# Token numbers in fp16, and one small operation moved, in a fused attention, scan and expert kernel

## The diff under test

The row of token numbers, which GpSimd writes and VectorE compares, is held in fp16 instead of fp32 (numbers up to 1,023). `mean_over_deviation(3, 1)`, a 128x4 operation that ScalarE's `silu(z)` of the second half waits for, stands in VectorE's program between the two gatings of the first half instead of behind both.

```diff
-        token = part(xin[:, 0, 0, 0:1], (1, TOK))
+        token = part(xin[:, 0, 0, 0:1], (1, TOK // 2)).bitcast(F16)
...
             gated(0, 0)
+            mean_over_deviation(3, 1)
             gated(0, 1)
-            mean_over_deviation(3, 1)
             gated(1, 0)
             gated(1, 1)
```

## The computation

```python
x = x + tanh(g_xattn[0]) * attention(layernorm(x), ctx)
x = x + tanh(g_ffn[0]) * ternary_ffn(layernorm(x))
x = x + tanh(g_xattn[1]) * selective_scan(ctx, z=layernorm(x))   # y * silu(z)
x = x + tanh(g_ffn[1]) * moe(layernorm(x))

def moe(x):          # 64 experts of 256 -> 96 -> 256, top 8
    probs = softmax(x @ router); topw, topi = top_k(probs, 8); topw /= topw.sum()
    xe = tokens of each expert, at most 128
    ye = (silu(xe @ gate[e]) * (xe @ up[e])) @ down[e]
    out[token] += ye * topw
```

## Where the time went without the edit

| | |
|---|---|
| median of 3 runs | 419.31 us (418.42 to 420.87) |
| profiled execution | 418.04 us, span 416.3 us |
| busy over the span: TensorE, VectorE, ScalarE, GpSimd | 83%, 75%, 63%, 67% |
| 262 to 400 us: busy TensorE, VectorE, GpSimd | 134.9, 68.9, 110.4 us of 138 |
| 262 to 400 us: TensorE's waits for `ssm<-routed,idx` (gathers) | 2.6 us, 4 times |
| multiplication in fp16 (L1701, 128x3072) at 239.94 | 1.76 us |
| gather at 240.12, beside it | 2.39 us |

### Its profile

How to read it: one execution, slowest core, us unless ns; L and a number is a source line. 1 busy time by engine, 2 the same in 40 slices (tenths; PEclk the granted TensorE clock), 3 DMA queues, 4 the chain that set the end, 5 groups by cost and what they waited for, 6 DMA issues and landing times.

```text
span 416.3 us, 7203 instructions
## 1 busy us (share of the span) xinstructions
PE 346.2 (83%) x2010; PEld 252.7 (61%) x2019; DVE 312.0 (75%) x696; ACT 263.1 (63%) x530; POOL 280.6 (67%) x228
## 2 busy tenths in 40 slices
PE   3945964699789889989985189999999999999990
PEld 2431652255346345545674178889988798998870
DVE  2999899989999999899889946555454535354555
ACT  0899999999978887797274344454445454445410
POOL 4200025699998999999623578878787887877740
PEclk9995895699999999999999579999999999999996
DMA  8930503569999999899101339888988888874567
GB/s 226 374 120 0 158 8 101 189 222 296 276 302 302 286 306 305 283 309 293 68 2 40 107 108 212 222 211 237 217 210 219 206 219 198 218 151 96 88 107 245
DMA packets 63482, 80.52 MB, mean 193 GB/s; under 512 B 7058, under 2 KB 43714, under 8 KB 63458
## 3 DMA queue, kind: packets, MB, share of 16 engines
q1 hardware_dynamic: 53456, 64.43, 49.6%
q0 software_dynamic: 8832, 15.74, 18.7%
q10 hardware_dynamic: 1170, 0.08, 0.3%
HBM read 70.13 MB, written 10.09 MB: 193 GB/s over the span
## 4 chain that ended last, share of the span: by engine, by line
PE 32%; POOL 18%; ACT 14%; DVE 14%; DMA 12%; issue 7%; SPq 2%; DVEq 0%; POOLq 0%; ACTq 0%
PE bank L1303 10%; POOL ssm L590 9%; PE bank L1341 8%; PE bank L1296 5%; DMA ssm<-routed,idx 5%; PE bank L1283 3%; DMA arena<-in_L_ffn_w_gate_up 3%; DVE bank L1540 2%; DVE ssm L1545 2%; POOL ffn L609 2%; POOL sums L676 2%; POOL ssm L595 2%; DMA ssm<-bc_rows 2%; DMA du<-sums 2%; ACT ssm L751 1%
## 5 line engine op out<-in xcount | busy, mean ns | idle before, releaser
L665 POOL DMA_INDIRECT ssm<-routed,idx x64 | 66.0, 1031 | 21.8 <-issue 13.7
L1545 DVE TENSOR_TENSOR_SCAN ssm<-ssm,bank 128x512 f32<-128x512 f32 x64 | 78.1, 1221 | 3.3 <-issue 1.0
L590 POOL TENSOR_TENSOR ssm<-ssm,bc_buf 128x1024 f32<-128x1024 f32 x31 | 73.0, 2356 | 7.3 <-DVE ssm L1545 3.4
L676 POOL DMA_INDIRECT sums<-ssm,idx x40 | 67.1, 1677 | 13.4 <-issue 9.8
L1770 DVE SCALAR_TENSOR_TENSOR ssm<-ssm,bank 128x96 f32<-128x96 f32 x64 | 20.0, 312 | 73.7 <-ACT ssm L964 73.6
L1303 PE MATMUL bank<-ssm,wguT 128*128 128x256 bf16 x576 | 72.4, 272 | 0.0
L1303 PEld LDWEIGHTS bank<-ssm,wguT 128*128 128x128 bf16 x576 | 56.1, 97 | 11.9 <-DVE ssm L1762 0.3
L964 ACT ACTIVATE ssm<-bank 128x96 f32<-128x96 f32 x64 | 16.0, 250 | 73.8 <-PE bank L1341 73.8
L1094 PE MATMUL bank<-ssm,ident 128*128 128x512 f32 x98 | 48.2, 605 | 8.1 <-POOL ssm L590 5.0
L1341 PE MATMUL bank<-arena,ssm 128*128 (+1 forms) x256 | 53.3, 331 | 1.6 <-ACT ssm L947 1.1
L1148 PE MATMUL bank<-xs,wguT 128*128 128x512 bf16 x185 | 45.2, 393 | 5.3 <-POOL xs L574 4.6
(11 more groups left out here) (227 smaller groups left out, 685.3 us busy)
## 6 DMA issues: line engine op xcount, KB each, us to landing
bc_buf<-bc_rows SPq DMA_DIRECT2D x32, 512.0 KB, 4.5
ssm<-bc_rows SPq DMA_DIRECT2D x22, 512.0 KB, 5.4
arena<-in_L_ffn_gate_proj SPq DMA_DIRECT2D x32, 192.0 KB
arena<-in_L_ffn_up_proj SPq DMA_DIRECT2D x32, 192.0 KB
arena<-in_L_ffn_down_proj SPq DMA_DIRECT2D x32, 192.0 KB
B_last<-bc_rows SPq DMA_DIRECT2D x10, 512.0 KB, 5.5
sums<-zero_f SPq DMA_DIRECT2D x1, 2304.0 KB, 14.0
arena<-in_L_ffn_w_gate_up SPq DMA_DIRECT2D x1, 2048.0 KB, 11.5
```

The source lines that it names most:

```text
L590: pool.tensor_tensor(prod[:, a:b, :], hs[:, a:b, :], C_buf[:, a:b, :], ALU.mult).then_inc(s.prod_ok, 1)
L665: pool.indirect_dma_start(out=xe[:, k, :], out_offset=None, in_=routed, in_offset=bass.IndirectOffsetOnAxis(ap=idx2[:, k, 0:1], axis=0)).t ...
L676: pool.indirect_dma_start(out=sums, out_offset=bass.IndirectOffsetOnAxis(ap=idx2[:, k, 1:2], axis=0), in_=ye[:, k, :], in_offset=None, com ...
L1545: dve.tensor_tensor_scan(hs[:, k % 4, :], dA[:, k % 3, :], x[:, :], 0.0, ALU.mult, ALU.add).then_inc(s.scan_ok, 1)
```

## Measured

The kernel needs nearly the same time, 0.35% less.

The changed kernel takes 417.87 us (415.66 to 420.11, 20 runs) against 419.08 us (417.31 to 421.54, 20 runs): ratio 0.9965, 95% interval 0.9948 to 0.9982. Its profiled execution took 419.97 us, with a span of 418.2 us. That is longer than the span shown for the kernel before, because in this execution the stages ahead of the router step ended some 4 us later: the first update of `x` began at 210.0 us, not at 205.8. The change does not touch those stages. So spans are compared here from the first gather on. From the first gather to the last GpSimd took 151.3 us, before 153.8. Of the 2.4 us that the end came sooner, TensorE's waits make up 1.4; the rest is not put down to one wait.

What follows compares the result with a forecast made beforehand. In the expert stage GpSimd and TensorE were taken to run level. About 2 us gained on GpSimd counted as 1.6 us, VectorE's own time and the move as zero: forecast 417.7 us, range 416.0 to 419.8.

Steps and rivals of the forecast that it cites:

- GpSimd decides when tokens land, and TensorE sets the pace otherwise: Expert stage, 262 to 400 us: TensorE busy 134.9 of 138 us; GpSimd starts each gather or scatter 0.30 us after the last.
- The copies of the next index: Expert stage: the copy of the next gather's index, behind the comparison on VectorE, would come sooner; no size given.
- The comparison would fall from 0.75 to 0.42 us: VectorE's comparison of token numbers, 24 times, 1,024 elements: 0.33 us less each with 16 bits, 8 us in all.
- VectorE's time by itself is worth nothing: Expert stage: VectorE's 8 us alone would bring nothing, as it waits for ScalarE about half of the stage.
- GpSimd would gain about 2 us: Expert stage: gathers and scatters held up about 4.9 us would shrink with the comparison, by 0.33 / 0.75.
- the excess: Time of 33 scatters and 51 gathers above about 1.60 and 0.97 us undisturbed: about 4.9 us over the stretch.
- The strongest way to the other side: Expert stage: fp16 comparisons hold GpSimd up 8 us against 4.9, kernel 422.5 us; chance of any slower result 0.08.
- the 0.8: GpSimd's holding up per us of VectorE's fp16 multiplication, from a gather of 2.39 us beside 1.76 us of it.
- The move was counted as zero: Router step: second half's activations about 0.3 us sooner, first half's second gating and TensorE's logits about 0.4 us later.
- The whole gain: Whole kernel: 1.6 us counted, of at most the 3.1 us that TensorE stands in the expert stage.

## Review

### Why the prediction was right, and where its terms were off

The main cause is the shorter comparison of token numbers. It holds up GpSimd, which runs beside VectorE and issues gathers and scatters without rest, for less time, so gathered tokens land sooner and TensorE waits less for them. Against the kernel before, the fp16 numbers alone gave a ratio of 0.993 (0.990 to 0.9959); the moved operation alone gave 1.0034 (1.0002 to 1.0066). The forecast was 417.7 us; the kernel takes 417.87 us.

- **GpSimd decides when tokens land, and TensorE sets the pace otherwise.** This held. In the expert stage every gather and scatter begins 0.30 us after the end of the one before in both kernels, and from the first gather to the last GpSimd takes 151.3 us in place of 153.8. The copies of the next index, which the prediction saw coming sooner, were in time in both, so they gave nothing. TensorE's waits for gathered tokens in the expert stage fell from 2.6 to 1.2 us, and from the first gather to the end the span is 177.8 us (177.4 in another execution) in place of 180.2.
- **The comparison would fall from 0.75 to 0.42 us.** It fell to 0.49 us. The estimate carried a shorter comparison in 16 bits (0.25 us for 384 elements) over to 1,024 elements and added 0.17 us for them; the measured step is 0.24 us, and why is not shown. VectorE gained 24 x 0.26, or 6.3 us, and not 8. Beside the measured 0.264 us: the Trainium skill, page "VectorE: DVE Perf Modes", section on the perf-mode tier table, lists `tensor_scalar` on 2,048 elements at 1,227 ns in fp32 and 693 ns in bf16, from which one estimates 267 ns for half as many. The trace agrees, with fp16 read and bf16 written.
- **VectorE's time by itself is worth nothing.** Shown: 42 reductions of 0.74 us, added to the changed kernel where VectorE has least to do, left its ratio to the kernel before at 0.9935 (0.9902 to 0.9967).
- **GpSimd would gain about 2 us.** It gained 2.5 us: above an undisturbed 1.60 us for a scatter and 0.95 us for a gather, the sum over the stage fell from 5.9 to 3.4 us. That the size came so close is in part luck. The prediction let the excess shrink in proportion to the comparison. In the timelines it hangs on what VectorE runs when a GpSimd instruction begins or would end; put down to those operations, the comparisons' part fell from about 3.8 to 0.5 us, and that of the split of `ye`, whose operations now fell there more often, rose from about 0.4 to 1.1 us. The other way round, 42 added comparisons in fp32 of the same 0.75 us raised that sum from 3.4 to 8.4 us, TensorE's waits for gathers from 1.2 to 3.8 us and the time to 423.29 us, a ratio of 1.0099 to the kernel before. The same time on VectorE with reductions did nothing, so the operation matters and not its length alone. The Trainium skill, page "GPSIMD Engine Reference", section Specifications, says that GpSimd shares its interfaces to SBUF, the on-chip memory, with VectorE and meets contention with instructions in a 2-port performance mode or with two SBUF inputs. These runs agree for the fp32 comparison (about 0.12 us of holding up each) and for the reduction (none), and a gather that began inside a subtraction of two tensors took 1.09 us, not 0.99.
- **The strongest way to the other side, the fp16 comparison holding GpSimd up for 0.8 us per us of it, did not come as a sum, though while it lasts it holds GpSimd up as hard.** A scatter that began with 0.20 us of the fp16 comparison left was longer by 0.09 us, one that began with 0.45 us of the fp32 comparison left by 0.33: in both, what was left less about 0.12 us. The gather beside the fp16 multiplication, from which the 0.8 was read, fits: it began with 1.58 us of it left and was longer by 1.44. What the rival had wrong is that each comparison would cost so: one that ran wholly inside a gather cost nothing (0.95 us).
- **The move was counted as zero.** The prediction saw both sides: activations sooner, TensorE's logits later. In the two profiled executions of the changed kernel the router step is 30.4 us, against 30.3 before, with the second selection now waiting 0.41 us for TensorE. So it brings nothing. Whether it costs more in the median stays open: both parts together gave 0.9965 (0.9948 to 0.9982) and 0.9943 (0.9916 to 0.997), fp16 alone 0.993, and these intervals overlap. With the operation one place further forward, TensorE's wait grew to 1.67 us, its clock fell to 0.50 in the profiled execution, and the kernel was 2.3 us slower than the changed one on the same chip, with a mean granted clock of 0.925 in the median run against 0.930. The prediction did not see that risk.

The whole gain was of about the size counted: 1.6 us forecast; measured 1.2 us by the medians and 1.5 us by the ratio in one comparison, 2.4 us by the ratio in the other (0.0035 and 0.0057 of 419).

### What to carry to other kernels

An engine that waits half of its time can still set the pace, by holding up a neighbour that never rests: compare how long the neighbour's instructions take beside each of its operations and elsewhere, and look at which operation runs when they begin and end, since one that lay inside a gather cost nothing here. Where VectorE works beside a busy GpSimd, a 16-bit type can be worth more than VectorE's own idle time suggests. A small operation moved ahead of another feeds one engine sooner and another later, and is priced by the wait that ends last: here TensorE's logits, not ScalarE's activations.

### What was not expected of the hardware

- What holds a GpSimd instruction up is the VectorE operation that is running as it begins or, in some cases, as it would end. Seven gathers and scatters of the kernel before, and five of the changed one, began inside a comparison that had 0.14 to 0.64 us left; each was longer than undisturbed by what was left less 0.11 to 0.14 us. A comparison that began inside a gather and was over some 0.12 us before the gather's end cost nothing, in fp32 too (0.95 us).
- The split of the result holds GpSimd up as well: a gather that began with 0.25 us of its subtraction of two tensors left, and one that began with 0.23 us of its conversion left, each took 1.09 us, not 0.99. In the changed kernel this comes to about 1.1 us over the stage, the comparisons to about 0.5.
- In the router step TensorE's granted clock, 1.00 (2.4 GHz) as a rule, fell to 0.50 (1.2 GHz) in three of the eight profiled executions: after a wait of 1.67 us with the operation moved further, with the move alone before that operation ran, and with the added comparisons some 48 us before the first of them, where the program up to there is that of the changed kernel, whose other executions kept 1.00. Each took longer in that step, 32.7, 30.8 and 32.0 us against 30.3 to 30.4 in the others. It can come by itself, so one trace's clock there says little about a change.
